# Stores of y moved from the sync engine to the scalar engine, and the keys' sum split between the scalar engine and GpSimd

**Profile.** How to read it: one execution, slowest core, us unless ns; L and a number is a source line. 1 busy time by engine, 2 the same in 40 slices (tenths; PEclk the granted TensorE clock), 3 DMA queues, 4 the chain that set the end, 5 groups by cost and what they waited for, 6 DMA issues and landing times.

```text
span 1390.2 us, 33789 instructions
## 1 busy us (share of the span) xinstructions
PE 1265.4 (91%) x9659; PEld 1141.4 (82%) x9659; DVE 1127.9 (81%) x4269; ACT 654.6 (47%) x1503; POOL 342.1 (25%) x458
## 2 busy tenths in 40 slices
PE   2368999999979999999999999999999999985995
PEld 1357788888866899999999999999999999983773
DVE  4279999999989968878888888788888888774773
ACT  2135556566522344444444444444444444433773
POOL 6023243334320001111111121111111111122775
PEclk9679999999979999999999999999999999996997
DMA  9211111111165570000000000000000000043661
GB/s 231 30 59 38 30 43 38 42 39 39 42 183 157 162 198 6 10 8 8 8 8 8 8 9 13 8 8 8 8 8 8 8 11 11 8 130 93 205 173 39
DMA packets 55609, 74.37 MB, mean 53 GB/s; under 512 B 15660, under 2 KB 37662, under 8 KB 55372
## 3 DMA queue, kind: packets, MB, share of 16 engines
q1 hardware_dynamic: 36685, 41.14, 11.1%
q0 software_dynamic: 18064, 31.41, 8.3%
q10 hardware_dynamic: 816, 1.31, 0.3%
HBM read 37.43 MB, written 40.44 MB: 56 GB/s over the span
## 4 chain that ended last, share of the span: by engine, by line
PE 75%; DVE 10%; issue 6%; DVEq 1%; POOL 1%; DMA 0%; ACT 0%; POOLq 0%; ACTq 0%
PE ps L917 22%; PE ps L918 21%; PE ps L907 9%; PE ps L826 6%; PE ps L809 6%; PE ps L1047 3%; PE ps L1056 3%; DVE ohr L1178 2%; DVE vals L1156 2%; PE ps L1037 2%; DVE den L1259 1%; DVE x_sb L1326 1%; PE ps L851 1%; PE ps L927 1%; PE ps L894 1%
## 5 line engine op out<-in xcount | busy, mean ns | idle before, releaser
L917 PE MATMUL ps<-yy,cnt_T 128*126 128x258 f32 x2450 | 662.3, 303 | 7.2 <-DVE x_sb L1326 5.8
L918 PE MATMUL ps<-yy,cnt_T 128*126 128x256 f32 x2450 | 610.5, 281 | 0.0
L735 ACT CAST cnt_T<-ps 128x512 fp32r<-128x512 f32 x625 | 358.9, 578 | 406.0 <-PE ps L907 403.1
L917 PEld LDWEIGHTS ps<-yy,cnt_T 128*126 128x126 f32 x2450 | 461.1, 188 | 16.1 <-DVE x_sb L1326 9.5
L918 PEld LDWEIGHTS ps<-yy,cnt_T 128*126 128x126 f32 x2450 | 460.9, 188 | 0.0
L1297 DVE TENSOR_SCALAR ohs<-iota_b,cols 128x256 bf16<-128x256 bf16 x1225 | 350.3, 286 | 0.0
L1296 DVE TENSOR_SCALAR oht<-iota_b,cols 128x128 bf16<-128x128 bf16 x1225 | 314.1, 257 | 10.5 <-PE ps L907 4.7
L907 PE MATMUL ps<-ohs,oht 128*128 128x256 bf16 x1225 | 237.8, 278 | 0.0
L620 POOL DMA_INDIRECT tokens_in<-x_sb,slot_u x50 | 62.3, 1246 | 326.0 <-DVE slot_u L1413 207.2
L907 PEld LDWEIGHTS ps<-ohs,oht 128*128 128x128 bf16 x1225 | 76.5, 98 | 26.4
L809 PEld LDWEIGHTS ps<-vals,ohr 128*128 128x128 bf16 x882 | 80.2, 116 | 20.8 <-DVE ohr L1178 16.3
(11 more groups left out here) (199 smaller groups left out, 1981.0 us busy)
## 6 DMA issues: line engine op xcount, KB each, us to landing
y_table<-yt SPq DMA_DIRECT2D x50, 250.0 KB
yy<-y_table POOLq DMA_DIRECT2D x6, 1792.0 KB, 12.5
tokens_in<-nobody SPq DMA_DIRECT2D x2, 5200.0 KB, 30.1
xs<-tokens_in SPq DMA_DIRECT2D x40, 260.0 KB, 2.9
x_sb<-in_x POOLq DMA_DIRECT2D x1, 4928.0 KB, 31.9
w_sb<-in_w SPq DMA_DIRECT2D x1, 2088.1 KB
w_sb<-in_w SPq DMA_DIRECT2D x1, 2048.0 KB
yy<-y_table POOLq DMA_DIRECT2D x1, 1536.0 KB, 7.6
```

Source lines behind the costliest of these rows:

```text
L735: act.copy(cnt_T[par][:].rearrange("p t h n -> p (t h n)"), ps[:, BANK[par], 0:(256 if par == 2 else 512)]).then_inc(a_cn, 1)
L917: pe.matmul(ps[0:NB + 1, 2 + h, 0:D + 2], w, yy[:, g, D:YW], start=(first and t == 0), stop=False)
L918: mm = pe.matmul(ps[0:NB + 1, 2 + h, 0:D], w, yy[:, g, 0:D], start=False, stop=(last and g == NG - 1))
```

**Old kernel.**

| | us |
|---|---|
| time, median of 3 (lowest to highest) | 1399.48 (1398.28 to 1400.58) |
| the profiled execution's own time | 1392.07 |
| span of its profile | 1390.2 |
| busy: PE / DVE / ACT / POOL | 1265.4 / 1127.9 / 654.6 / 342.1 |
| mean granted TensorE clock, share of full speed | 0.96 |
| from 200 to 250 us: PE / DVE / ACT / POOL busy, of 50.00 | 49.41 / 50.00 / 30.77 / 18.75 |
| from 60 to 70 us: PE / DVE / ACT / POOL busy, of 10.00 | 0.00 / 0.00 / 0.00 / 0.00 |

**Reference program.**

```python
xn = layernorm(x)
mean = segment_sum(xn[src_of_edge], dst_of_edge) / max(count, 1)
gnn = xn @ W1.T + b1 + mean @ W2.T + b2
q, k, v = xn @ Wq.T, xn @ Wk.T, xn @ Wv.T
q, k = elu(q) + 1, elu(k) + 1           # = relu(t) + exp(-relu(-t))
context = k.T @ v; k_sum = k.sum(nodes) # per head, 8 heads of 32
mix = (q @ context) / max(q . k_sum, 1e-6) @ Wproj.T + bproj
x = x + gnn + mix
out = x + ffn(layernorm(x))             # one expert of 32 per token
```

**Change tried.** The stores of y are issued by ScalarE, one step behind its copy into yt and ahead of the next block's kv_act; SyncE keeps the loads. The keys' sum, one operation of VectorE, becomes a Relu on ScalarE (kf) and an addition on GpSimd; the semaphore v_kf is replaced by a_kp (the Relu) and p_kf (the sum). Hunks that only declare semaphores are left out.

```diff
--- before.py
+++ after.py
@@ -403,20 +403,21 @@
                 sp.dma_start(x_sb[a:b, 0:EARLY, 0:D], x_v[a:b, 0:EARLY]).then_inc(s_in0, 16)
             load_window(0, 0)
             sp.wait_ge(r_start, 1)
-            for w in range(1, NG):
-                load_window(w, sp.value_load(starts[0:1, w:w + 1], min_val=0, max_val=E - GE))
-            sp.dma_start(bias_sb[:], bias3.rearrange("a d -> () a d").to_broadcast([128, 3, D])).then_inc(s_w, 16)
-            sp.dma_start(wp_sb[:], wproj.rearrange("(c p) o -> p c o", p=128)).then_inc(s_w, 16)
-            sp.dma_start(rw_sb[:], rw.rearrange("(c p) o -> p c o", p=128)).then_inc(s_rt, 16)
-            sp.dma_start(rb_sb[:], rb.rearrange("n -> () n").to_broadcast([128, NE])).then_inc(s_rt, 16)
-
-            def store_y(s, par):
-
-                sp.wait_ge(a_hi, s + 1)
-                sp.wait_ge(v_lo, s + 1)
-                sp.dma_start(y_v[:, bass.ds(s, 1), :], yt[:, par:par + 1, :].bitcast(F32)).then_inc(y_out[par], 16)
-
-            run(sp, NS, [(0, store_y)])
+
+            def load_windows(w0, w1):
+
+                for w in range(w0, w1):
+                    load_window(w, sp.value_load(starts[0:1, w:w + 1], min_val=0, max_val=E - GE))
+
+            def load_rest():
+
+                sp.dma_start(bias_sb[:], bias3.rearrange("a d -> () a d").to_broadcast([128, 3, D])).then_inc(s_w, 16)
+                sp.dma_start(wp_sb[:], wproj.rearrange("(c p) o -> p c o", p=128)).then_inc(s_w, 16)
+                sp.dma_start(rw_sb[:], rw.rearrange("(c p) o -> p c o", p=128)).then_inc(s_rt, 16)
+                sp.dma_start(rb_sb[:], rb.rearrange("n -> () n").to_broadcast([128, NE])).then_inc(s_rt, 16)
+
+            load_windows(1, NG)
+            load_rest()
             for k in range(2):
                 sp.wait_ge(y_out[k], 16 * NS // 2)
             sp.wait_ge(v_at, G)
@@ -497,6 +498,12 @@
                 gp.wait_ge(a_xn, s + 1)
                 gp.tensor_tensor(x_sb[:, s, 0:D], x_sb[:, s, 0:D], z[:, par], ALU.add).then_inc(v_base, 1)
 
+            def add_keys(s, par):
+
+                gp.wait_ge(a_kp, s + 1)
+                gp.wait_ge(a_kx, s + 1)
+                gp.tensor_tensor(kf[:, par], kf[:, par], kx[:, par], ALU.add).then_inc(p_kf, 1)
+
             def add_exponents(s, par):
 
                 gp.wait_ge(a_qx, s + 1)
@@ -510,7 +517,7 @@
                     gp.tensor_tensor(l, w, h.bitcast(F32), ALU.subtract).then_inc(p_wl, 1)
 
             low_weights()
-            run_mixed(gp, [(AHEAD, NS, of_pair(root1)), (AHEAD + 4, NS, add_root), (AHEAD + 4, NS, add_exponents)], PEEL)
+            run_mixed(gp, [(AHEAD, NS, of_pair(root1)), (AHEAD + 4, NS, add_keys), (AHEAD + 4, NS, add_root), (AHEAD + 4, NS, add_exponents)], PEEL)
             gp.wait_ge(s_w, 32)
             gp.tensor_tensor(biast, bias_sb[:, 0], bias_sb[:, 1], ALU.add).then_inc(v_bias, 1)
             gp.wait_ge(v_bias, 1)
@@ -669,6 +676,12 @@
                 for t in range(2):
                     act.activation(xn[:, t], x_sb[:, s - 1 + t, 0:D], ACT.Identity, bias=nm[:, t:t + 1], scale=rs[:, t:t + 1]).then_inc(a_xn, 1)
 
+            def store_y(s, par):
+
+                act.wait_ge(a_hi, s + 1)
+                act.wait_ge(v_lo, s + 1)
+                act.dma_start(y_v[:, bass.ds(s, 1), :], yt[:, par:par + 1, :].bitcast(F32)).then_inc(y_out[par], 16)
+
             def xt_high(s, par):
 
                 act.wait_ge(pe_tr, s + 1)
@@ -681,9 +694,10 @@
                 wait(act, pe_cx, s - 1)
                 act.copy(vv[:, par].rearrange("p (c n) -> p c n", c=2)[:, :, 0:128],
                          ps[0:NB, 2 + par, 256:512].rearrange("p (c n) -> p c n", c=2)).then_inc(a_v, 1)
-                wait(act, v_kf, s - 1)
+                wait(act, p_kf, s - 1)
 
                 act.activation(kx[:, par], ps[0:NB, 2 + par, 0:256], ACT.Relu, scale=-1.0).then_inc(a_rl, 1)
+                act.activation(kf[:, par], ps[0:NB, 2 + par, 0:256], ACT.Relu).then_inc(a_kp, 1)
                 act.wait_ge(pe_q, s + 1)
                 wait(act, p_qf, s - 1)
                 act.activation(qx[:, par], ps[0:NB, 0, 256:512], ACT.Relu, scale=-1.0).then_inc(a_ql, 1)
@@ -715,7 +729,7 @@
             for h, w in ((wkv_h, w_raw[:, 0]), (wyz_h, w_raw[:, 1]), (wq_h, wq_raw[:])):
                 act.copy(h, w).then_inc(a_wh, 1)
             act.wait_ge(s_id, 4)
-            run_mixed(act, [(AHEAD + 1, NS, of_pair(norm)), (LATE + 2, NG, store_slots), (AHEAD + 3, NS, kv_act), (AHEAD + 2, NS, xt_high),
+            run_mixed(act, [(AHEAD + 1, NS, of_pair(norm)), (LATE + 2, NG, store_slots), (AHEAD + 4, NS, store_y), (AHEAD + 3, NS, kv_act), (AHEAD + 2, NS, xt_high),
                             (AHEAD, NS, of_pair(less_mean))], PEEL)
 
             def keep_turned(g, par):
@@ -832,7 +846,7 @@
                 pe.wait_ge(v_xl, s + 1)
                 if isinstance(s, int) and s == 0:
                     pe.wait_ge(p_wl, 3)
-                wait(pe, v_kf, s - 1)
+                wait(pe, a_kp, s - 1)
                 wait(pe, a_v, s - 1)
                 project(ps[0:NB, 2 + par, :], par, wkv_h, wkv_l).then_inc(pe_kv, 1)
                 project(ps[0:NB, 0, 256:512], par, wq_h, wq_l).then_inc(pe_q, 1)
@@ -843,7 +857,7 @@
 
             def context(s, par):
 
-                pe.wait_ge(v_kf, s + 1)
+                pe.wait_ge(p_kf, s + 1)
                 pe.wait_ge(a_v, s + 1)
                 if isinstance(s, int) and s == 0:
                     pe.wait_ge(s_id, 4)
@@ -1201,12 +1215,6 @@
                 v.tensor_tensor(xt_l[:, par], ps[:, 0, 0:250].rearrange("p (c n) -> p c n", c=2), xt_h[:, par].bitcast(F32),
                                 ALU.subtract).then_inc(v_xl, 1)
 
-            def keys(s, par):
-
-                v.wait_ge(a_kx, s + 1)
-                wait(v, pe_cx, s - 1)
-                v.scalar_tensor_tensor(kf[:, par], ps[0:NB, 2 + par, 0:256], 0.0, kx[:, par], ALU.max, ALU.add).then_inc(v_kf, 1)
-
             def low(s, par):
 
                 v.wait_ge(a_hi, s + 1)
@@ -1214,7 +1222,7 @@
                 v.tensor_tensor(yt[:, par, 0:D], ps[0:NB, 4 + par, 0:D], yt[:, par, D:2 * D].bitcast(F32), ALU.subtract).then_inc(v_lo, 1)
 
             run_mixed(v, [(AHEAD, NS, stats1), (LATE + 1, NG, pick_rank), (AHEAD, NS, stats2),
-                          (AHEAD + 3, NS, xt_low), (LATE, NG, hot_block), (LATE + 1, NG, sum_rank), (AHEAD + 4, NS, keys), (LATE, NG, count_own), (LATE, NG, values), (LATE + 1, NG, hot_rank), (AHEAD + 4, NS, low)],
+                          (AHEAD + 3, NS, xt_low), (LATE, NG, hot_block), (LATE + 1, NG, sum_rank), (LATE, NG, count_own), (LATE, NG, values), (LATE + 1, NG, hot_rank), (AHEAD + 4, NS, low)],
                       PEEL, {LATE - 1: first_part, LATE + 2: second_part, LATE + 9: third_part})
             checks()
             fit()
```

More of the change, by code:

```diff
@@ L336, in gps_layer @@
         p_b, pe_tr, pe_kv, pe_yz = sem("p_b"), sem("pe_tr"), sem("pe_kv"), sem("pe_yz")
-        a_kx, v_kf, a_v, a_y, v_base, pe_cx = (sem(n) for n in (
-            "a_kx", "v_kf", "a_v", "a_y", "v_base", "pe_cx"))
+        a_kx, p_kf, a_v, a_y, v_base, pe_cx = (sem(n) for n in (
+            "a_kx", "p_kf", "a_v", "a_y", "v_base", "pe_cx"))
         v_cx, v_bd, pe_ct, v_ct, pe_m, v_m = (sem(n) for n in (
@@ L347, in gps_layer @@
         g_in = [sem(f"g_in{k}") for k in range(UN)]
-        p_ve = sem("p_ve")
+        p_ve, a_kp = sem("p_ve"), sem("a_kp")
         s_rt, s_ew, f_st, f_ag, f_mean, f_rs, f_xf, f_tr, f_xt, f_lg, f_lb = (sem(n) for n in (
```

**Forecast.** It took a 31.5 us ScalarE stall at the start, then 50 steps of 6.44 us, as the bounds. 49 steps times 2.1 us add 103 us; less 31.5 it is 71 us more: 1471 us (1435 to 1520).

**Outcome.** The kernel now needs 7.1% more time.

The changed kernel takes 1498.86 us (median; 1498.2 to 1503.07) against 1400.03 us for the kernel before on the same chip: ratio 1.0713, 95% interval 1.069 to 1.0737. It is 98.8 us slower. The profiled execution took 1499.29 us, its span is 1497.5 us.

What follows compares the result with a forecast made beforehand.

Steps and rivals of the forecast that it cites:

- the loop: First stage: ScalarE's store waits for low ahead of kv_act, so ScalarE and VectorE no longer overlap; about 8.5 us a step.
- The stall that was to be saved: Start of the first stage: ScalarE's 31.5 us wait for a store of y behind window loads, nearly all removed.
- The length of a step: First stage, per block of nodes: 6.44 us before, about 8.5 us after, 2.1 us more in each of 49 steps.
- the store's issue: On ScalarE, ahead of kv_act: issuing the store of y adds 0.26 us a step, as on SP.
- handoffs in all: Between engines, with prefix ranks that wait for TensorE's transposition: they raise 8.36 us to about 8.5 us a step.
- VectorE's part: VectorE from xt_l to the end of low: 5.09 us, less 0.34 for the keys' sum, is 4.75 us.
- the keys' 0.34: On VectorE: the keys' sum is removed, worth 0.34 us of spacing a step.
- ScalarE's part: ScalarE from vv to the end of xt_h: 3.02 us, plus one more Relu at 0.33 us.
- 103 less 31.5: Whole kernel: 49 steps times 2.1 us add 103 us; less the 31.5 us stall, 71 us slower.
- GpSimd's extra sum: On GpSimd: the added keys' sum fits into its idle time; no cost was given.
- the way to the other side: First stage: ScalarE's store finds low done, steps stay 6.2 to 6.4 us; 1365 us, given little chance (faster: 0.07).
- TensorE's clock: TensorE idles about 2 us each step; a falling granted clock would lengthen steps, partly allowed for in the upper bound.

**Why the prediction was right, and by how much it was short.**

The prediction said 1471 us (1435 to 1520) for a kernel of 1400 us; it took 1498.86 us. Direction and mechanism were right, the price of a step was too low.

**The main cause.** A wait for VectorE's last operation of a step was put ahead of ScalarE's main block of work. ScalarE ran its program in order: in the kernel after, the copy vv, whose input TensorE had finished at 215.95 us, started at 217.66, behind the store. With the store of y(s) ScalarE waits for the low part of y(s); behind that stand the copies and exponentials of the next block (kv_act) and the copy xt_h. VectorE's following step waits for both, for kv_act by way of TensorE, whose transposition and prefix ranks (part of the routing of edges) come behind it. At the end of that step stands the next low part. So ScalarE and VectorE, which had overlapped, take turns. This is shown and not only argued: the kernel before with nothing added but that wait took 1496.75 us (ratio 1.0718), with its beats up from 6.63 to 8.82 us behind a stall that stayed; and the changed kernel with the store moved behind kv_act and xt_h, and nothing else altered, took 1362.28 us (ratio 0.9749). Of the lengthening, the wait is the larger part; the issue of the store in that place adds 0.5 us a beat.

The two ways back to VectorE close the loop at nearly the same time. From 150 to 450 us the waits of the kernel after were (engine, tile, line, releaser: us in total, times, longest):

```profile
DVE prod L1176 <- PE ps L815: 91.8, 32, 3.4
...
PE ps L833 <- ACT qf_all L709: 57.9, 32, 2.7
```

So VectorE waited for TensorE's prefix ranks, and TensorE for qf_all of kv_act, while in two neighbouring beats xt_h was done 0.29 and 0.45 us before xt_l started. A store between kv_act and xt_h, which would open only one of them, was not tried.

That ScalarE, VectorE and GpSimd work strictly first in, first out is also what the Trainium skill states (TensorE: Matmul & The Clock Gate, "Architectural detail: the array is 16× 32×32, not 1× 128×128"); for ScalarE the trace agrees, with 223.8 us of idle time before the operation behind the store.

**The stall that was to be saved.** The prediction counted 31.5 us, during which the third copy into yt, which has two places, waited for the first store of y, queued behind the window loads. That held: the wait is absent after the change, comes back with 32.4 us when the changed kernel gets its stores back on SyncE, and once the loop is opened the kernel is 35 us faster than before (1397.5 to 1362.28), of which the keys' split by itself had brought 4 us (1393.74).

**The length of a step, the term that was mis-sized.** The prediction added up one round of the loop from a step of the kernel before and came to 8.5 us; measured were 9.32 us (456.8 us from the first to the last of the 50 copies into yt, over 49). Four parts of the loop, from the timeline of the kernel after, as means over two steps:

| part of the loop | predicted | measured |
|---|---|---|
| VectorE, start of xt_l to end of low | 4.75 | 5.45 (211.27 to 217.01; 221.00 to 226.16) |
| end of low to vv, with the store's issue | 0.26 | 0.62 (207.50 to 208.09; 217.01 to 217.66) |
| ScalarE from vv to the end of xt_h | 3.35 | 2.89 (208.09 to 210.98; 217.66 to 220.55) |
| end of xt_h to xt_l, while VectorE ends other work | 0.14, handoffs in all | 0.37 (210.98 to 211.27; 220.55 to 221.00) |
| sum | 8.50 | 9.33 |

VectorE's part was taken from one step of the kernel before, 5.09 us; the neighbouring step had 5.91, from 212.25 to 218.16:

```profile
212.25 0.39 DVE L1201 TENSOR_TENSOR xt_l<-ps,xt_h 128x250 fp32r<-128x250 f32 x1
...
214.09 1.45 DVE L1147 TENSOR_TENSOR_SCAN pre<-restart,ohI 128x450 bf16<-128x450 bf16 x1
...
214.54 1.53 POOL L504 TENSOR_TENSOR qf_all<-qf_all,qx 125x256 f32 x1
...
217.75 0.41 DVE L1214 TENSOR_TENSOR yt<-ps,yt 125x256 fp32r<-125x256 f32 x1
```

GpSimd computes its square roots once for two blocks, so steps alternate, and one step is no measure. A mean of the two, less the keys' 0.34, is 5.16; the rest of the way to 5.45 is GpSimd beside VectorE, below. The store's issue counted 0.27 us of sequencer time as expected, but the wait ahead of it and the start behind it make 0.5 us: with the wait alone added to the kernel before the beat is 8.82 us, with the stores alone moved 9.33 us. ScalarE's part was counted 0.46 us too long, an error to the other side: in the step it was taken from, ScalarE's operations started up to 0.53 us apart; after the change nothing held them up.

In the sum: 9.32 less the old beat (327.3 us, which is 389.2 less 30.4 less the stall, over 49 is 6.68) is 2.64, times 49 is 129 us; less 31.5 it is 98 us. The prediction had 103 less 31.5. Here too one error took from another: it counted 49 regular beats, and the regular beats differ by 2.94 us (9.32 less 6.38), which would make 144 us; the beats at the start and the end are not regular (the last three take 8.2 us after the change). With the right step alone its sum would have overshot (144 less 31.5 is 112 us); that it came as near as 28 us is partly luck.

**The other half of the change.** The prediction gave GpSimd's extra sum no price, since it fits into idle time. It does fit, but it slows its neighbour: in every second step the one-hot of ranks on VectorE takes 1.88 instead of 1.35 us, while beside it GpSimd's sum of the queries, which now comes behind the keys' sum, takes 1.84 us; in the other steps that sum takes 0.72 us. Most of this was there before at another place: in the step shown above the sum of the queries took 1.53 us beside the scan, which took 1.45 us and takes 1.09 after the change. Against the kernel in which the stores alone were moved, where VectorE's part of the loop is 5.63 us (210.75 to 216.64; 220.47 to 225.84), the split saves VectorE 0.18 us a step, not 0.34, and adds 0.26 us to ScalarE's part (2.63 us there, 217.29 to 219.92). In the loop, where both count, that about cancels: 9.32 us a beat with the split, 9.33 without. It is not the cause: the keys' split alone is 0.3% faster than the kernel before (1393.74 us), and with the stores alone moved it takes 1491.98 us.

The Trainium skill says that a VectorE instruction with two inputs in SBUF contends with a GpSimd instruction that reads SBUF, because they share a read port (SBUF — State Buffer, "Who interferes with whom"). The trace agrees: both inputs of the one-hot lie in SBUF, and both sides grow when they overlap. GpSimd's sum ends at 217.27 us, 0.60 us after the one-hot, which is near its undisturbed 0.72 us, as if it had waited for the one-hot to end; no run here was made to show that it did.

**What the prediction named as the way to the other side.** It said that with the step unchanged and only the stall gone the kernel would take 1365 us, and gave that little chance since the order of the programs spoke against it. With the store behind kv_act and xt_h in that order the kernel took 1362.28 us.

**TensorE's clock.** The prediction expected TensorE to idle about 2 us in each step and left room for a falling clock. TensorE waited 1.8 us a step on the mean (57.9 us in 32 steps), 2.68 us in every second one. The clock did fall; in most beats that did not reach the loop, and in four of these 32 it added 0.6 us each. The last section has the rows.

**What to carry to other kernels.**

Before a wait is moved to another engine's program, write down what stands behind it there and who waits for that: if the awaited engine needs it for its next step, a loop closes, and the period becomes the sum of the work along it, as here (9.32 us, from parts that had overlapped in 6.38). Put such a store at the place where the engine is idle anyway or has just issued what the others need, here behind xt_h; the same move cost 7.1% in one place and gained 2.5% in the other. Size a step from a whole period of its pattern, not from one step.

**What was not expected of the hardware.**

TensorE's granted clock fell after the longer idle times of the loop, and mostly late. Windows of 1 us in the kernel after (length; busy us of PE, PEld, DVE, ACT, POOL with instructions; granted clock, DMA share, GB/s):

```profile
208.00:209.00 1.00, 0.00 (x0) 0.00 (x0) 0.00 (x0) 0.91 (x4) 0.00 (x0) 1.00 0.18 47
209.00:210.00 1.00, 0.28 (x3) 0.30 (x4) 0.00 (x0) 1.00 (x5) 0.00 (x0) 1.00 0.32 78
210.00:211.00 1.00, 0.93 (x9) 0.49 (x7) 0.36 (x1) 0.98 (x4) 0.00 (x0) 0.77 0.30 113
211.00:212.00 1.00, 1.00 (x14) 1.00 (x12) 1.00 (x5) 0.00 (x0) 0.37 (x1) 0.50 0.05 18
...
216.00:217.00 1.00, 1.00 (x6) 1.00 (x6) 1.00 (x3) 0.00 (x0) 1.00 (x1) 0.50 0.00 0
217.00:218.00 1.00, 1.00 (x6) 0.84 (x5) 0.35 (x2) 0.34 (x2) 0.27 (x1) 0.81 0.01 2
218.00:219.00 1.00, 0.76 (x4) 0.27 (x2) 0.00 (x0) 1.00 (x6) 0.00 (x0) 1.00 0.34 88
```

TensorE is idle from 208 to 209 at a granted clock of 1.00 (2.4 GHz). In this beat the clock falls to 0.50 (1.2 GHz) only when TensorE is busy again, stays there until past 217 and is back at 1.00 in the window from 218. From 160 to 310 us it fell eight times, each time at an idle time of 2.67 to 2.69 us, from 0.5 us ahead of its end to 2.7 us behind it; in the beats after the eight idle times of 0.39 to 1.54 us in between it did not fall. The slow step shown cost TensorE its slack but not the loop its time, since TensorE still waited for ScalarE at the end of it (start, duration, idle before and releaser):

```profile
219.29 0.40 PE L833 MATMUL ps<-ident,xn 125*128 125x125 f32 x2 [0.53 <-ACT qf_all L709]
```

In this step 0.53 us of slack were left, and 2.68 us in the step before it, in which the clock was high.

Four times from 150 to 450 us the clock fell before the transposition, which lies on the loop. This is the first of them (start, duration, idle before and releaser), and below it the window of 1 us in which it starts:

```profile
190.46 0.65 PE L833 MATMUL ps<-ident,xn 125*128 125x125 f32 x2 [2.68 <-ACT qf_all L709]
```

```profile
190.00:191.00 1.00, 0.54 (x3) 0.51 (x4) 0.00 (x0) 1.00 (x5) 0.00 (x0) 0.53 0.31 84
```

The transposition took 0.65 instead of 0.40 us, the prefix ranks behind it 0.58 instead of 0.35, and the beat 10.18 us instead of 9.57. Whether the clock would set the time of a shorter loop was not tried.
